# Attention: one exponential per row of 2304 scores in place of three of 768, with the row's sum taken from it

## The chip, the cores and the metric

The kernel runs on one core of one Trainium2 chip. The core has five engines that run side by side and meet only through semaphores: TensorE (PE in the profile; PEld is its weight load), VectorE (DVE), ScalarE (ACT), GpSimd (POOL) and SyncE (SP, which here only issues DMAs). Times are device microseconds (us) of one execution. The kernel before takes 2926.85 us, the median of three runs (2924.36 to 2929.19). Every duration below comes from one further execution, the profiled one, which took 2926.82 us; its instructions span 2925.24 us of it.

## The reference

One transformer block on a 48 x 48 grid of tokens (2304 tokens) with 768 channels, 12 heads of 64 channels, in fp32:

```python
xn = layernorm(x, ln1_g, ln1_b)
q, k, v = split(xn @ qkv_w + qkv_b)                 # per head: 2304 x 64
attn = (q * scale) @ k.T + rel_h + rel_w            # per head: 2304 x 2304, two relative-position terms
out  = softmax(attn, axis=-1) @ v
x = x + out @ proj_w + proj_b
x = x + gelu(layernorm(x, ln2_g, ln2_b) @ mlp_w1 + mlp_b1) @ mlp_w2 + mlp_b2
```

The softmax of a query row takes the maximum of its 2304 scores, the exponential of each score less that maximum, and the sum of the 2304 exponentials; the output of the row is divided by this sum at the end.

## The kernel before

The program is four phases one after the other: QKV with the relative-position products, attention, projection with the second norm, MLP. The change is in `phase_attention` alone.

**Groups and steps.** Attention walks through 72 groups: for each of 12 heads, 6 chunks of 384 queries. A group is three tiles of 128 queries (`qt` = 0, 1, 2), and each tile has 2304 keys, handled as three pieces of 768 (`c` = 0, 1, 2). So a group has nine steps, s = 3 qt + c. Every engine runs the same loop over groups and steps (`groups`, line 673), each with its own body `step(g, p, s)`, and the bodies hold in program order what that engine does in that step. There is no planner: the order on each engine is the order of the code, and semaphore counts keep the engines together. Three things run at once, shifted by a fixed number of steps (`earlier(g, p, s, lag)`, line 687):

- Scores of step n: POOL adds the two relative terms into `bias` (line 786), PE multiplies queries and keys into one of two `score_ps` buffers (L820), DVE adds bias and scores into `probs` and takes the piece's maximum on the way (L869). After the third piece of a tile DVE forms the tile's negated maximum (L883).
- Exponentials, three steps behind (lag 3): ACT turns a piece of `probs` into exponentials in place (L931), and its accumulator gives the sum of that piece into `sums`.
- Transposes, eleven steps behind (lag 11), and products, twelve behind: in each step PE transposes two blocks of 128 keys (three transposes for each block, L832) into two of three `turn_ps` buffers; ACT copies each block out as the high part `pT_hi` (L919), DVE forms the low part `pT_lo` as the block less its high part (L879), and one step later PE multiplies values by both parts (L845) into `out_ps`.

Within a step ACT does the two copies first and then the exponential. DVE does the maximum first, then the two low parts, then what else the step has. PE does scores, then the two blocks of transposes, then four products of the step before.

**The waits that matter.** Block kt may be transposed only when the low part of block kt - 3 is done, since they share a buffer (`wait(pe, lo_done, TT * g2 + kt - 2)`, line 830). In step u the blocks are 2u and 2u + 1; so the second block of a step waits for the low part of the first block of the step before. A low part waits for its copy (`hi_done`, line 878), a copy for its transposes (`turned`, line 917). At u = 0, 3 and 6 PE waits for the exponentials of the pieces that it is about to transpose (line 828). ACT waits for the tile's maximum before an exponential (line 929).

**Once in a group.** At s = 2 ACT copies the finished `out_ps` to `oT` (L923). At s = 4 PE, ahead of its scores, multiplies `oT` by a fold matrix in six small matmuls (L813), and DVE scales the result by the reciprocal of the row sums (L890, L892). At s = 4 DVE also adds up the nine partial sums of the group before into `total` (three per row, L896), and at s = 5 it takes the reciprocal (L900). SP then stores the group's output.

Of the kernel before, what the change touches and what calls it, by code (L numbers as in the profile page):

```python
# [14 lines left out]
P = 128  # L15
# [26 lines left out]
def wait(eng, sem, value):  # L42

    if isinstance(value, int) and value <= 0:
        return
    eng.wait_ge(sem, value)
# [585 lines left out]
def phase_attention(nc, io, con, scr, front, nxt):  # L632
# [9 lines left out]
    with ExitStack() as ctx:  # L642
# [6 lines left out]
        pT_lo = [n_.sb(f"pT_lo{i}", [P, CH], F32R) for i in range(6)]  # L649
        mx = [n_.sb(f"max{i}", [P, 3]) for i in range(6)]  # L650
        nmax = [n_.sb(f"negmax{i}", [P, 1]) for i in range(6)]
        sums = [n_.sb(f"sums{i}", [P, 3, 3]) for i in range(2)]
        total = [n_.sb(f"total{i}", [P, 3]) for i in range(2)]
        rinv = [n_.sb(f"rinv{i}", [P, 3]) for i in range(2)]
        oT = [n_.sb(f"oT{i}", [P, CH]) for i in range(2)]
# [39 lines left out]
        def none(g):  # L695
            return isinstance(g, int) and not 0 <= g < GROUPS

        with nc.Block() as block:
# [94 lines left out]
            @block.tensor  # L793
            def _(pe):
                def step(g, p, s):
                    n, qt, c = 9 * g + s, s // 3, s % 3
                    bank = score_ps[(p + s) % 2]
                    if s == 0 and not none(g):
                        pe.wait_ge(q_in[p], 32 * (g // 2) + 32)
                        wait(pe, k_in, 64 * (g // NCH))  # L800
                    if isinstance(g, int) and g == 0 and s == 0:
                        pe.wait_ge(front["k_first"], 64)
                    if not none(g):
                        wait(pe, added, n - 1)
                    if s == 6 and not none(g - 2):
                        pe.wait_ge(normed, g - 1)
                    if s == 4 and not none(g - 2):

                        pe.wait_ge(oT_done, g - 1)
                        if none(g):  # L810
                            wait(pe, added, 9 * GROUPS)
                        for t in range(3):
                            last = pe.matmul(bank[:, t // 2, CH + HD * (t % 2):CH + HD * (t % 2 + 1)],  # L813
                                             oT[p][:, t * P:(t + 1) * P], con["fold"][:, :], start=True, stop=True)
                        last.then_inc(folded, 1)
                    if not none(g):
                        slot = ((g // NCH) % 2) * 2 * TOK
                        for part in range(2):
                            for j in range(2):
                                last = pe.matmul(bank[:, j, 0:CH], qg[p][:, qt * P:(qt + 1) * P],  # L820
                                                 keys[:, ds(slot + (part * TOK + c * KEYS + j * CH), CH)],
                                                 start=(part == 0), stop=(part == 1))
                        last.then_inc(scored, 1)
                    turn = earlier(g, p, s, 11)
                    if turn:
                        g2, p2, u = turn
                        if u % 3 == 0:
                            pe.wait_ge(exped, 9 * g2 + 6 + u // 3 + 1)
                        for kt in (2 * u, 2 * u + 1):
                            wait(pe, lo_done, TT * g2 + kt - 2)  # L830
                            for t in range(3):
                                last = pe.transpose(turn_ps[kt % 3][:, t * P:(t + 1) * P],  # L832
                                                    probs[3 * p2 + t][:, kt * P:(kt + 1) * P], con["ident"][:, :])
                            last.then_inc(turned, 1)
                    product = earlier(g, p, s, 12)
                    if product:
                        g2, p2, u = product
                        if u % 3 == 0:
                            pe.wait_ge(v_in[u // 3], 16 * (g2 // NCH) + 16)
                        if u == 0:  # L840
                            wait(pe, oT_done, g2)
                        for kt in (2 * u, 2 * u + 1):
                            pe.wait_ge(lo_done, TT * g2 + kt + 1)
                            for q, part in enumerate((pT_hi, pT_lo)):
                                last = pe.matmul(out_ps[:, 0:CH], values[:, kt, :], part[kt % 6][:, :],  # L845
                                                 start=(kt == 0 and q == 0), stop=(kt == TT - 1 and q == 1))
                            last.then_inc(multiplied, 1)

                groups(pe, step)

            @block.vector
            def _(v):
# [10 lines left out]
                def step(g, p, s):  # L863
                    n, qt, c = 9 * g + s, s // 3, s % 3
                    bank = score_ps[(p + s) % 2]
                    tile = 3 * p + qt
                    score_waits(g, p, s)
                    if not none(g):
                        v.tensor_tensor_reduce(  # L869
                            out=probs[tile][:, c * KEYS:(c + 1) * KEYS].rearrange("p (a b) -> p a b", b=CH),  # L870
                            in0=bank[:, :, 0:CH], in1=bias[c][:, :].rearrange("p (a b) -> p a b", b=CH),
                            scale=1.0, scalar=LOWEST, op0=ALU.add, op1=ALU.max,
                            accum_out=mx[tile][:, c:c + 1]).then_inc(added, 1)
                    turn = earlier(g, p, s, 11)
                    if turn:
                        g2, p2, u = turn
                        for kt in (2 * u, 2 * u + 1):
                            v.wait_ge(hi_done, TT * g2 + kt + 1)
                            v.tensor_tensor(pT_lo[kt % 6][:, :], turn_ps[kt % 3][:, 0:CH],  # L879
                                            pT_hi[kt % 6][:, :].bitcast(F32), ALU.subtract).then_inc(lo_done, 1)  # L880
                    if c == 2 and not none(g):
                        v.wait_ge(added, n + 1)
                        v.tensor_reduce(nmax[tile][:, :], mx[tile][:, :], axis=AX.X, op=ALU.max,  # L883
                                        negate=True).then_inc(maxed, 1)
                    if s == 4 and not none(g - 2):
                        v.wait_ge(inverted, 2 * g - 2)
                        if not none(g - 4):
                            v.wait_ge(o_out[p], 16 * ((g - 2) // 2))
                        v.wait_ge(folded, g - 1)
                        v.tensor_tensor(o[p][:, 0:2, :], bank[:, 0, CH:512].rearrange("p (t d) -> p t d", d=HD),  # L890
                                        rinv[p][:, 0:2].unsqueeze(2).to_broadcast([P, 2, HD]), ALU.mult)
                        v.tensor_scalar(o[p][:, 2, :], bank[:, 1, CH:CH + HD], rinv[p][:, 2:3], None,  # L892
                                        ALU.mult).then_inc(normed, 1)
                    if s == 4 and not none(g - 1):
                        v.wait_ge(exped, 9 * g)
                        v.tensor_reduce(total[1 - p][:, :], sums[1 - p][:, :, :], axis=AX.X,  # L896
                                        op=ALU.add).then_inc(inverted, 1)
                    if s == 5 and not none(g - 1):
                        v.wait_ge(inverted, 2 * g - 1)
                        v.reciprocal(rinv[1 - p][:, :], total[1 - p][:, :]).then_inc(inverted, 1)  # L900
                    if isinstance(g, int) and g == GROUPS and s >= 3:

                        at = slice((s - 3) * C, (s - 2) * C)
                        v.wait_ge(nxt["w_split"], s - 2)
                        v.tensor_tensor(nxt["w_lo"][:, at], w_raw[:, at],
                                        nxt["w_hi"][:, at].bitcast(F32), ALU.subtract).then_inc(nxt["w_lo_done"], 1)
# [4 lines left out]
            def _(act):  # L911
                def step(g, p, s):
# [12 lines left out]
                    if exp:  # L925
                        g2, p2, s2 = exp
                        qt, c = s2 // 3, s2 % 3
                        tile = 3 * p2 + qt
                        act.wait_ge(maxed, 3 * g2 + qt + 1)
                        at = probs[tile][:, c * KEYS:(c + 1) * KEYS]  # L930
                        act.activation(at, at, ACT.Exp, bias=nmax[tile][:, 0:1],  # L931
                                       accum_out=sums[p2][:, qt, c:c + 1]).then_inc(exped, 1)
                    if isinstance(g, int) and g == GROUPS and s >= 3:

                        act.wait_ge(nxt["w_in"], 16)
# [593 lines left out]
```

## Time and profile before

| | |
|---|---|
| median of three runs | 2926.85 us |
| profiled execution | 2926.82 us, span 2925.24 us |
| attention, first to last exponential | 462.9 to 1839.2 us |
| busy over the whole span | PE 2850.9 us (97%), PEld 2809.1 (96%), DVE 1958.4 (67%), ACT 1566.8 (54%), POOL 1235.5 (42%) |
| ACT in attention, ACTIVATE alone | L931: 648 of 939 ns, L919: 1296 of 489 ns |
| granted TensorE clock, mean of the span | 0.992 |

A row of the timeline gives the start in us from the span's start, the length in us, the engine, the line of the kernel, the operation, the tensors (out<-in), and how many instructions were merged into the row (x6); in brackets stands the idle time of the engine just before it and the instruction that ended that idle time. Instructions on one engine can overlap a little: the next starts while the last is still writing. A row of the stage view gives a stretch A:B, its length, then busy time and count for PE, PEld, DVE, ACT and POOL, the granted clock, the DMA share and GB/s. A row of the groups gives line, engine, operation, tensors, shape, count, busy us, mean ns of one, and idle time before with what ended it. In attention the engines' own idle time says little: an engine that waits for PE each step costs nothing as long as PE itself never waits.

### The profile page before, as it was taken

How to read it: one execution, taken by the hardware profiler on the slowest of the kernel's cores; microseconds unless marked ns; L12 is line 12 of the kernel's file. 1: busy time of each engine (PE TensorE's matmuls, PEld its weight loads, DVE VectorE, ACT ScalarE, POOL GpSimd, SP SyncE). 2: the span in 40 equal slices, each digit the busy share in tenths (PEclk: the TensorE clock that was granted, in tenths of full speed). 3: DMA queues.
4: the chain of work that ended last, by engine and by line, in shares of the span. 5: the costliest groups of instructions: out<-in, count | busy, mean ns of one | idle time of the engine just before them, and what ended most of it. 6: DMA issues, size and time to landing. Idle time of an engine off the chain costs nothing. (4 is left out here: it accounts for less than half of the span.)

```text
span 2925.2 us, 61685 instructions
## 1 busy us (share of the span) xinstructions
PE 2850.9 (97%) x18036; PEld 2809.1 (96%) x18036; DVE 1958.4 (67%) x4320; ACT 1566.8 (54%) x3444; POOL 1235.5 (42%) x1467
## 2 busy tenths in 40 slices
PE   6999998999999999999999999898999999999999
PEld 6999987999999999999999999798999999999999
DVE  7632226999999999999999999675434444443443
ACT  4433226888888888888888888533111111111110
POOL 3200006777777777777777777353000001000000
PEclk9999999999999999999999999999999999999999
DMA  4568785123132231231231310497210115110101
GB/s 156 189 193 245 233 240 158 27 67 71 24 72 48 45 71 35 61 71 27 66 72 24 71 37 20 143 302 233 85 35 33 48 48 206 69 48 32 48 17 49
DMA packets 259262, 272.07 MB, mean 93 GB/s; under 512 B 98241, under 2 KB 228801, under 8 KB 256001
## 3 DMA queue, kind: packets, MB, share of 16 engines
q1 hardware_dynamic: 249872, 229.99, 27.3%
q0 software_dynamic: 9328, 41.29, 4.5%
q8 instruction: 35, 0.57, 0.1%
q14 instruction: 27, 0.21, 0.0%
HBM read 172.36 MB, written 98.87 MB: 93 GB/s over the span
## 5 line engine op out<-in xcount | busy, mean ns | idle before, releaser
L786 POOL TENSOR_TENSOR pr_o<-rel 128x384 f32<-128x384 f32 x864 | 707.9, 841 | 239.2 <-DVE max L869 208.4
L919 ACT ACTIVATE pT_hi<-turn_ps 128x384 fp32r<-128x384 f32 x1296 | 565.8, 489 | 190.0 <-PE turn_ps L832 190.0
L879 DVE TENSOR_TENSOR pT_lo<-turn_ps,pT_hi 128x384 fp32r<-128x384 f32 x1296 | 659.9, 551 | 4.0 <-ACT pT_hi L919 2.9
L931 ACT ACTIVATE probs<-probs,negmax 128x768 f32<-128x768 f32 x648 | 608.2, 939 | 8.7 <-DVE negmax L883 8.7
L820 PE MATMUL score_ps<-keys,queries 128*128 (+1 forms) x2592 | 571.8, 342 | 12.0 <-PEq L200 7.2
L832 PE MATMUL turn_ps<-ident,probs 128*128 128x128 f32 x3888 | 531.8, 273 | 3.0 <-DVE pT_lo L879 2.8
L845 PE MATMUL out_ps<-pT_hi,values 128*128 128x384 f32 x1296 | 490.1, 378 | 0.1
L832 PEld LDWEIGHTS turn_ps<-ident,probs 128*128 128x128 f32 x3888 | 463.7, 140 | 27.6 <-DVE pT_lo L879 5.4
L820 PEld LDWEIGHTS score_ps<-keys,queries 128*128 128x128 f32 x2592 | 461.0, 189 | 15.7 <-issue 8.3
L869 DVE CUSTOM_DVE_ANT_0 probs<-score_ps,pr_o 128x768 f32<-128x768 f32 x432 | 411.8, 953 | 93.0 <-POOL pr_o L786 51.4
L845 PE MATMUL out_ps<-pT_lo,values 128*128 128x384 f32 x1296 | 435.7, 336 | 0.0
L786 POOL TENSOR_TENSOR bias<-rel 128x384 f32<-128x384 f32 x432 | 353.8, 840 | 102.5 <-DVE max L869 102.5
L1375 ACT ACTIVATE pr_o<-ml_h_ps,ml_b 128x384 f32<-128x384 f32 x96 | 55.7, 582 | 497.7 <-PE ml_h_ps L1193 497.7
L1296 POOL COPY ml_b<-mlp_b 128x3 f32<-128x3 f32 x16 | 5.5, 346 | 676.7 <-ACT pr_o L1375 664.0
L845 PEld LDWEIGHTS out_ps<-pT_lo,values 128*128 128x128 f32 x1296 | 246.6, 190 | 0.0
L845 PEld LDWEIGHTS out_ps<-pT_hi,values 128*128 128x128 f32 x1296 | 245.1, 189 | 0.5 <-DVE pT_lo L879 0.4
L360 PE MATMUL qkv_ps<-xT_hi,keys 128*128 (+1 forms) x864 | 234.8, 343 | 7.6 <-DVE keys L520 6.9
L1397 DVE TENSOR_TENSOR ml_acc<-ml_acc,ml_o_ps 128x384 f32<-128x384 f32 x192 | 106.4, 554 | 192.8 <-PE ml_o_ps L1343 192.8
L1408 DVE CAST ml_h_hi<-pr_o 128x384 fp32r<-128x384 f32 x144 | 52.3, 363 | 272.1 <-ACT pr_o L1375 272.1
L869 DVE CUSTOM_DVE_ANT_0 probs<-score_ps,bias 128x768 f32<-128x768 f32 x216 | 206.3, 955 | 25.1 <-PE score_ps L820 12.5
L360 PEld LDWEIGHTS qkv_ps<-xT_hi,keys 128*128 128x128 f32 x864 | 161.0, 192 | 8.6 <-issue 3.8
L1193 PE MATMUL ml_h_ps<-ml_xT,keys 128*128 128x384 f32 x864 | 156.1, 338 | 7.8 <-ACT pr_o L1375 7.8
(142 smaller groups left out, 4830.3 us busy)
## 6 DMA issues: line engine op xcount, KB each, us to landing
qk_parts<-qkv_parts SPq DMA_DIRECT2D x72, 384.0 KB, 2.8
keys<-qk_parts SPq DMA_DIRECT2D x48, 576.0 KB, 8.9
ml_raw<-in_w_up SPq DMA_DIRECT2D x16, 1152.0 KB, 6.1
ml_raw<-in_w_down SPq DMA_DIRECT2D x16, 1152.0 KB, 5.4
rel_q<-qk_parts POOLq DMA_DIRECT2D x48, 288.0 KB, 4.7
v_parts<-qkv_parts SPq DMA_DIRECT2D x36, 384.0 KB, 3.6
queries<-qk_parts SPq DMA_DIRECT2D x144, 96.0 KB, 2.4
values<-v_parts SPq DMA_DIRECT2D x36, 384.0 KB, 3.5
```

The source lines that it names most:

```text
L360: last = pe.matmul(ps[oc][:, 0:CH], wt[:, w0:w0 + P], xt[:, k, ds(ch * CH, CH)], start=(k == 0 and q == 0), stop=(k == KC - 1 and q == 2))
L786: last = pool.tensor_tensor(bias[c][:, half * CH:(half + 1) * CH].rearrange("p (a h w) -> p a h w", h=BH, w=BW), rows, cols, ALU.add)
L820: last = pe.matmul(bank[:, j, 0:CH], qg[p][:, qt * P:(qt + 1) * P], keys[:, ds(slot + (part * TOK + c * KEYS + j * CH), CH)], start=(part ...
L832: last = pe.transpose(turn_ps[kt % 3][:, t * P:(t + 1) * P], probs[3 * p2 + t][:, kt * P:(kt + 1) * P], con["ident"][:, :])
L845: last = pe.matmul(out_ps[:, 0:CH], values[:, kt, :], part[kt % 6][:, :], start=(kt == 0 and q == 0), stop=(kt == TT - 1 and q == 1))
L869: v.tensor_tensor_reduce(out=probs[tile][:, c * KEYS:(c + 1) * KEYS].rearrange("p (a b) -> p a b", b=CH), in0=bank[:, :, 0:CH], in1=bias[c ...
L879: v.tensor_tensor(pT_lo[kt % 6][:, :], turn_ps[kt % 3][:, 0:CH], pT_hi[kt % 6][:, :].bitcast(F32), ALU.subtract).then_inc(lo_done, 1)
L919: act.activation(pT_hi[kt % 6][:, :], turn_ps[kt % 3][:, 0:CH], ACT.Copy).then_inc(hi_done, 1)
L931: act.activation(at, at, ACT.Exp, bias=nmax[tile][:, 0:1], accum_out=sums[p2][:, qt, c:c + 1]).then_inc(exped, 1)
L1193: last = pe.matmul(bank[:, 0:CH], w[:, w0:w0 + P], xT[:, part, k, :], start=(k == 0 and q == 0), stop=(k == KC - 1 and q == 2))
L1375: act.activation(y[f][:, :], h_ps[f][:, 0:CH], ACT.Gelu, bias=b1[(j // 3) % 2][:, f:f + 1]).then_inc(gelu, 1)
L1397: v.tensor_tensor(at, at, o_ps[r % 3][:, 0:CH], ALU.add).then_inc(added, 1)
```

## The change

`phase_attention` now issues one exponential per tile of 128 queries, over all 2304 scores, in the step in which it issued the first of three before (s = 3, 6, and 0 of the next group). The accumulator of that one instruction is the row's whole sum and goes straight into `total`; `sums` and DVE's addition at s = 4 are gone. The counts follow: `exped` grows by 3 in a group in place of 9, `inverted` by 1 in place of 2. PE waits for exponentials only at u = 0, for all three tiles of the group. DVE's reciprocal at s = 5 waits for `exped`. A new wait keeps ACT from writing `total` before the reciprocal of two groups earlier has read it.

```diff
-        sums = [n_.sb(f"sums{i}", [P, 3, 3]) for i in range(2)]
...
-                        if u % 3 == 0:
-                            pe.wait_ge(exped, 9 * g2 + 6 + u // 3 + 1)
+                        if u == 0:
+                            pe.wait_ge(exped, 3 * g2 + 3)
...
                     if s == 4 and not none(g - 2):
-                        v.wait_ge(inverted, 2 * g - 2)
+                        v.wait_ge(inverted, g - 1)
...
-                    if s == 4 and not none(g - 1):
-                        v.wait_ge(exped, 9 * g)
-                        v.tensor_reduce(total[1 - p][:, :], sums[1 - p][:, :, :], axis=AX.X,
-                                        op=ALU.add).then_inc(inverted, 1)
                     if s == 5 and not none(g - 1):
-                        v.wait_ge(inverted, 2 * g - 1)
+                        v.wait_ge(exped, 3 * g)
                         v.reciprocal(rinv[1 - p][:, :], total[1 - p][:, :]).then_inc(inverted, 1)
...
-                        act.wait_ge(maxed, 3 * g2 + qt + 1)
-                        at = probs[tile][:, c * KEYS:(c + 1) * KEYS]
-                        act.activation(at, at, ACT.Exp, bias=nmax[tile][:, 0:1],
-                                       accum_out=sums[p2][:, qt, c:c + 1]).then_inc(exped, 1)
+                        if c == 0:
+                            act.wait_ge(maxed, 3 * g2 + qt + 1)
+                            if qt == 0:
+                                wait(act, inverted, g2 - 1)
+                            act.activation(probs[tile][:, :], probs[tile][:, :], ACT.Exp, bias=nmax[tile][:, 0:1],
+                                           accum_out=total[p2][:, qt:qt + 1]).then_inc(exped, 1)
```

## Rows read from the trace of the kernel before

**Rows 1.** Busy time by engine from 480 to 1840 us, the steady part of attention.
```profile
480.00:1840.00 1360.00, 1359.79 (x9348) 1337.11 (x9347) 1251.61 (x3041) 1166.30 (x2625) 1037.90 (x1267) 1.00 0.22 51
```

**Rows 2.** What PE's transposes (line 832) waited for: us, times.
```profile
  DVE pT_lo L879: 8.2, 17
```

**Rows 3.** ScalarE's groups of instructions by shape: copies and exponentials.
```profile
L931 ACT ACTIVATE probs<-probs,negmax 128x768 f32<-128x768 f32 x648 | 608.2, 939 | 8.7 <-DVE negmax L883 8.7
...
L919 ACT ACTIVATE pT_hi<-turn_ps 128x384 fp32r<-128x384 f32 x1296 | 565.8, 489 | 190.0 <-PE turn_ps L832 190.0
...
L1359 ACT ACTIVATE pr_w_hi<-ml_raw 128x768 fp32r<-128x768 f32 x48 | 40.3, 839 | 66.5 <-PE ml_o_ps L1343 61.4 <-DMA ml_raw<-in_w_up 3.6 <-DMA ml_raw<-in_w_down 1.5
...
L504 ACT ACTIVATE keys<-qkv_raw 128x2304 fp32r<-128x2304 f32 x1 | 2.1, 2132 | 0.1
```

**Rows 4.** Timeline of the drain of attention, step 0 behind the last group.
```profile
1834.62 0.96 ACT L931 ACTIVATE probs<-probs,negmax 128x768 f32<-128x768 f32 x1
...
1835.55 0.88 ACT L919 ACTIVATE pT_hi<-turn_ps 128x384 fp32r<-128x384 f32 x2
...
1836.08 1.02 DVE L879 TENSOR_TENSOR pT_lo<-turn_ps,pT_hi 128x384 fp32r<-128x384 f32 x2 [0.65 <-ACT pT_hi L919]
...
1836.69 0.31 PEld L832 LDWEIGHTS turn_ps<-ident,probs 128*128 128x128 f32 x3 [0.33 <-DVE pT_lo L879]
...
1837.00 0.42 PE L845 MATMUL out_ps<-pT_hi,values 128*128 128x384 f32 x1
```

**Rows 5.** Timeline of steps 6, 7 and 8 of one group.
```profile
1213.14 0.82 PE L832 MATMUL turn_ps<-ident,probs 128*128 128x128 f32 x6
...
1213.66 0.87 ACT L919 ACTIVATE pT_hi<-turn_ps 128x384 fp32r<-128x384 f32 x2 [0.29 <-PE turn_ps L832]
...
1214.42 0.94 ACT L931 ACTIVATE probs<-probs,negmax 128x768 f32<-128x768 f32 x1
...
1215.71 0.88 ACT L919 ACTIVATE pT_hi<-turn_ps 128x384 fp32r<-128x384 f32 x2 [0.27 <-PE turn_ps L832]
...
1216.45 1.02 DVE L879 TENSOR_TENSOR pT_lo<-turn_ps,pT_hi 128x384 fp32r<-128x384 f32 x2
...
1217.08 0.75 PEld L832 LDWEIGHTS turn_ps<-ident,probs 128*128 128x128 f32 x6
...
1217.64 0.96 DVE L869 CUSTOM_DVE_ANT_0 probs<-score_ps,bias 128x768 f32<-128x768 f32 x1 [0.17 <-PE score_ps L820]
...
1217.83 0.42 PE L845 MATMUL out_ps<-pT_hi,values 128*128 128x384 f32 x1
```

**Rows 6.** Timeline of steps 0, 1 and 2 of the next group.
```profile
1219.31 0.82 PE L832 MATMUL turn_ps<-ident,probs 128*128 128x128 f32 x6
...
1219.91 0.87 ACT L919 ACTIVATE pT_hi<-turn_ps 128x384 fp32r<-128x384 f32 x2 [0.34 <-PE turn_ps L832]
1220.67 0.94 ACT L931 ACTIVATE probs<-probs,negmax 128x768 f32<-128x768 f32 x1
...
1223.25 0.75 PEld L832 LDWEIGHTS turn_ps<-ident,probs 128*128 128x128 f32 x6
```

**Rows 7.** Timeline of steps 3, 4 and 5, with the fold ahead of step 4.
```profile
1225.50 0.82 PE L832 MATMUL turn_ps<-ident,probs 128*128 128x128 f32 x6
...
1226.85 0.78 PE L813 MATMUL score_ps<-fold,oT 128*128 128x64 f32 x6
...
1228.82 0.87 ACT L919 ACTIVATE pT_hi<-turn_ps 128x384 fp32r<-128x384 f32 x2 [0.69 <-PE turn_ps L832]
...
1230.12 0.75 PEld L832 LDWEIGHTS turn_ps<-ident,probs 128*128 128x128 f32 x6
```

**Rows 8.** DVE's addition of the partial sums: duration ns min/median/max.
```profile
L896 DVE TENSOR_REDUCE total<-sums x72: 152/153/156, 481.5 to 1843.1; 128x3 f32<-128x9 f32 x72
```

**Rows 9.** Timeline of the fill: the first group's last tile and the first transposes.
```profile
472.46 0.94 ACT L931 ACTIVATE probs<-probs,negmax 128x768 f32<-128x768 f32 x1 [1.91 <-DVE negmax L883]
...
474.51 0.76 PEld L832 LDWEIGHTS turn_ps<-ident,probs 128*128 128x128 f32 x6
```

## The prediction

> **What bounds the kernel now.** I read the stage view first, because a share over the whole span mixes four phases. In the steady part of attention PE is busy for 1359.79 of 1360.00 us at a granted clock of 1.00, DVE for 1251.61 (92%), ACT for 1166.30 (86%) [rows 1]. So PE sets the pace there, and whatever ACT saves is worth nothing unless PE waits for ACT. Next I asked what PE's transposes waited for: in all of attention DVE's low parts held them 17 times, 8.2 us together [rows 2]; the middle of the phase has 0.21 us of idle PE left for that [rows 1], so these waits lie in its fill and drain. The groups then give ACT's prices [rows 3], and the timelines show how much room there is between the engines: ACT idles about 0.3 us ahead of each pair of copies, waiting for PE [rows 5], and DVE about 0.17 us ahead of a maximum.
>
> So attention can hardly gain. The question is whether one long exponential makes PE wait where three short ones did not.
>
> **The change part by part.**
>
> *The long exponential.* An exponential of 768 columns lasts 939 ns; copies of 768 and of 2304 columns last 839 and 2132 ns [rows 3], so 1536 more columns cost 1293 ns (0.842 ns each). What counts is how long ACT is held up: in the drain, where ACT does not wait, a pair of copies starts 1835.55 - 1834.62 = 0.93 us behind an exponential's start, the read of its accumulator included [rows 4]. So the long one holds ACT for 0.93 + 1.29 = 2.22 us. Three short ones held it for 2.79 us; ACT is freed of 0.57 us per tile, 216 x 0.57 = 123 us in all, and none of it is on the path, as PE is busy throughout. But those 2.22 us now come in one piece, and a step of PE takes only some 2.06 us, 0.9 of which ACT needs for copies.
>
> Bounds of the 2.22: below, the 2304-column copy taken as it stands, which leaves out the 0.10 us by which an exponential exceeds a copy at 768 columns: 2.12. Above, no saving at all: 2.79. I take 2.22, since the slope comes from a row of just this width.
>
> *What the delay sets off.* The drain of before shows the chain: copies start late at 1835.55, DVE waits for them 0.65 us and starts the low parts at 1836.08, and PE's weight load for the second block of transposes waits 0.33 us and starts at 1836.69 [rows 4]. From the start of the copies to that weight load is 1836.69 - 1835.55 = 1.14 us. Undisturbed, the second block's load comes 0.37 us behind the first's (six loads in 0.75 us, the last one 0.14 long: spacing 0.122, times three). PE wins a little back: from that load to the first product it is 1837.00 - 1836.69 = 0.31 us in the drain, and 1217.83 - (1217.08 + 0.37) = 0.38 us undisturbed [rows 5]. So the loss is the delay of the load less 0.07 us.
>
> Step 6 to 8: exponential at 1214.42, next copies at 1214.42 + 2.22 = 1216.64 instead of 1215.71 (0.93 late), load possible at 1216.64 + 1.14 = 1217.78; planned at 1217.08 + 0.37 = 1217.45 [rows 5]. Delay 0.33, loss 0.26 us.
>
> Step 0 to 2: 1220.67 + 2.22 + 1.14 = 1224.03 against 1223.25 + 0.37 = 1223.62 [rows 6]. Delay 0.41, loss 0.34 us. It is larger because the copies of step 0 started 0.60 us behind the transposes (1219.31 to 1219.91), those of step 6 0.52 (1213.14 to 1213.66).
>
> Step 3 to 5: the exponential of step 2 is gone, so copies can start at 1225.50 + 0.52 = 1226.02 and the exponential, 0.76 later as in step 6, at 1226.78; then 1226.78 + 2.22 + 1.14 = 1230.14, against 1230.12 + 0.37 = 1230.49 [rows 7]. The fold ahead of step 4 gives ACT the time; 0.35 us are left, loss nothing. If the cover of the fold were gone, this one would cost as much as the others.
>
> Does the delay end there? The low parts of step 7 start 0.71 us late (1216.64 + 0.53 = 1217.17, not 1216.45). DVE's next maximum had 0.17 us of idle time [rows 5], so it comes 0.54 late, of which PE's own loss covers 0.26; the rest melts over the next two steps. The maximum is not urgent: PE may run two score buffers ahead. So a loss repeats, but does not grow.
>
> *Sum.* 72 x 0.26 + 71 x 0.34 = 18.7 + 24.1 = 42.8 us (the last step 0 lies in the drain).
>
> *Fill and drain.* In the fill PE's first transposes now need the whole last tile: 472.46 + 2.22 + 0.09 (end of the accumulator's read) + 0.06 = 474.83, not 474.51 [rows 9]: +0.3. In the drain the copies of 1835.55 start at 1836.84, so +1.3, and two later steps lose their exponentials and with them a wait like that 0.33 each (less 0.07): -0.5. Together about +1 us.
>
> *Edits at nothing.* DVE's addition, 72 x 0.153 = 11 us [rows 8], lies on an engine with 8% to spare; it goes, and DVE is late by 0.1 us less at step 5. The wait of the reciprocal at step 5 is for an exponential issued five steps earlier. The new wait of ACT for `inverted` is for a reciprocal seven steps old; if it ever held, the copies of the next step are queued behind it and PE would stand, but seven steps are 14 us. PE's waits at u = 3 and 6 go, and held nothing. PE's wait at u = 0 becomes one for the tile issued two steps before: done at 1220.67 + 2.22 + 0.09 + 0.06 = 1223.04, needed at 1223.25 [rows 6]; it fits by 0.21 us, and had it not, the 0.34 us of the same step would partly cover it. No DMA moves.
>
> ACT is idle ahead of its copies until PE delivers, with 14% to spare in the stage [rows 1, 5], and is no bound that grouping could lift. The Trainium skill (Perfetto Trace Analysis, Optimizing Scalar/DVE Operations) says that grouping into larger operations helps if the engine is saturated, while breaking instructions up may help if it is not but causes bubbles elsewhere. By its first half the 123 us would count; by its second the change goes the wrong way, and the rows speak for the second.
>
> **Against the time.** The profiled execution took 2926.82 us, the median is 2926.85, so the two need no correction: 2926.8 + 42.8 + 1 = 2970.6, say 2971 us.
>
> **Rivals.**
>
> *PE is not held up.* The third `turn_ps` buffer and PE's queue may absorb the delay. The point from which it decides: at step 6 the load is in time if ACT is held no longer than 2.22 - 0.26 = 1.96 us, at step 0 than 1.88. For it: PE waited nowhere in 1360 us [rows 1], and the planned load times rest on evenly spaced rows. Against it: 1.96 would need 0.67 ns a column where the rows give 0.842, and the drain shows PE waiting in just this way. Then only fill and drain are left, and the freed ACT could at most take away the waits that are there: 2926.8 + 1 or less, 2927 us.
>
> *The third exponential holds PE too.* DVE has 1251.61 us of work in 1360; the steps behind the long exponentials add waits of about 0.7, 0.8 and 0.2 us in a group, and step 4 has its scaling on top. A group takes 19.2 us: three steps from 6 to 0 take 1219.31 - 1213.14 = 6.17, from 0 to 3 1225.50 - 1219.31 = 6.19, and with the fold in them, from 2 to 5, 1230.12 - 1223.25 = 6.87 [rows 5 to 7]. So the stretch holds 70.8 groups, DVE works 17.7 us in each, and with the waits needs 17.7 + 1.7 = 19.4 of 19.2 + 0.6. It fits by 0.4. If it does not, a delay from step 4 reaches step 6 or 7, and each group loses a third time, some 0.3 us: 72 x 0.3 = 22 us more, 2993 us. For it: the small margin; against it: 0.35 us of room at step 5.
>
> *No fixed part is saved.* ACT is held 2.79 us: step 6 loses 0.83, step 0 0.91, step 3 0.57 - 0.35 - 0.07 = 0.15: 59.8 + 64.6 + 10.8 + 1 = 136 us, 3063 us. Against it: the 2304-column row.
>
> **How the numbers follow.** My forecast 0.70, no hold-up 0.11, the third exponential 0.15, no saving 0.04. The forecast's own range: 2.12 us on ACT gives 72 x 0.16 + 71 x 0.24 + 1 = 30 (2956); 0.60 us for all copies gives 143 x 0.34 + 1 = 50 (2976), 0.52 for all 143 x 0.26 + 1 = 38 (2965). With the third exponential and some more, the range of 8 in 10 reaches to 3002; downward I go to 2944, since a slack that rows place to 0.1 us moves the sum by 143 x 0.1 = 14 us. A measurement tells 0.2% (5.9 us) from no change. Faster by more than that needs time that PE does not have to give: 0.02. Within it: most of the no hold-up case, 0.09. Slower: 0.89.
>
> **What would show it.** The after profile should have L931 once per tile (216) at about 2.23 us, pairs of copies right behind it without idle time, DVE's low parts waiting for `pT_hi` in steps 7, 1 and slightly 4, PE's loads of line 832 waiting about 0.3 to 0.4 us for DVE in steps 8 and 2 and not in step 5, and ACT's busy share lower. A group should take 19.8 us rather than 19.2. I am wrong if PE shows no wait in those steps, if it waits in step 5 or 6 as well, or if the exponential is not near 2.2 us.

## The result: 1.8% slower

The changed kernel takes 2979.79 us (median of four runs, 2977.45 to 2982.57) against 2928.02 us of the kernel before (four runs, 2924.36 to 2931.93). The ratio is 1.0177, with a 95% interval of 1.0159 to 1.0195: 52 us slower. The forecast was 2971 us, 44 us slower than its own base of 2926.8, with a range of 2944 to 3002. The span of the profiled execution grew by 2977.8 - 2925.2 = 52.6 us, and its granted clock is 0.993 against 0.992, so the clock has no part in it.

The same stretch of attention after the change (columns as in [rows 1]: PE, PEld, DVE, ACT, POOL, clock):

```profile
480.00:1840.00 1360.00, 1351.19 (x9008) 1283.61 (x9007) 1194.59 (x2868) 1011.11 (x1706) 1007.94 (x1232) 1.00 0.22 51
```

ACT fell from 1166.30 to 1011.11 us, as it was meant to. But PE got through 9008 matmuls where it had done 9348: the stretch holds fewer groups. Matmul records overlap and are modelled, so PE's busy time hides most of its waits; the weight loads show them better, 1283.61 us busy against 1337.11.

Two groups of the page before the change, DVE's low parts and PE's weight loads for the transposes (count | busy, mean ns | idle time before, and what ended it):

```profile
L879 DVE TENSOR_TENSOR pT_lo<-turn_ps,pT_hi 128x384 fp32r<-128x384 f32 x1296 | 659.9, 551 | 4.0 <-ACT pT_hi L919 2.9
...
L832 PEld LDWEIGHTS turn_ps<-ident,probs 128*128 128x128 f32 x3888 | 463.7, 140 | 27.6 <-DVE pT_lo L879 5.4
```

The groups that answer to these and to [rows 3], after the change:

```profile
L914 ACT ACTIVATE pT_hi<-turn_ps 128x384 fp32r<-128x384 f32 x1296 | 581.3, 491 | 353.5 <-PE turn_ps L831 341.6
L878 DVE TENSOR_TENSOR pT_lo<-turn_ps,pT_hi 128x384 fp32r<-128x384 f32 x1296 | 659.6, 550 | 91.3 <-ACT pT_hi L914 90.5
...
L831 PEld LDWEIGHTS turn_ps<-ident,probs 128*128 128x128 f32 x3888 | 461.3, 140 | 66.5 <-DVE pT_lo L878 42.5
...
L928 ACT ACTIVATE probs<-probs,negmax 128x2304 f32<-128x2304 f32 x216 | 480.0, 2222 | 9.9 <-DVE negmax L882 9.9
```

The chain stands in these four lines: the exponential lasts 2222 ns; DVE's low parts now wait 90.5 us for ACT's copies (2.9 before), and PE's weight loads 42.5 us for the low parts (5.4 before). ACT itself idles more than before, 341.6 us waiting for PE (190.0 before). The engine that was relieved waits longer, and the one that sets the pace waits too.

The waits of PE's weight loads (waiter, ended by: us, times, longest). Before, from 480 to 1840 us, there is one line:

```profile
PEld turn_ps L832 <- DVE pT_lo L879: 0.9, 3, 0.3
```

After, from 480 to 1890 us, there are three, and the second is one that the forecast did not have:

```profile
PEld turn_ps L831 <- DVE pT_lo L878: 38.1, 143, 0.5
PEld score_ps L819 <- issue: 15.6, 34, 0.5
PEld turn_ps L831 <- ACT probs L928: 1.0, 1, 1.0
```

143 waits for DVE are two in each group. The program writes out the first four groups and runs the other 68 in a loop, two groups in a pass; every engine ends a pass with a branch back to the loop's start. 34 is the number of passes. "issue" means that the engine waited for nothing that the profile shows. The one wait for the exponential (L928) lies at 1889.75 us, in the drain.

The timeline of steps 6 to 8 of a group in the middle of a pass of the loop, in answer to [rows 4, 5]:

```profile
1223.30 2.22 ACT L928 ACTIVATE probs<-probs,negmax 128x2304 f32<-128x2304 f32 x1
...
1225.41 0.20 ACT L928 ACTIVATION_READ_ACCUMULATOR probs<-probs,negmax 128x1 f32 x1
...
1225.50 0.87 ACT L914 ACTIVATE pT_hi<-turn_ps 128x384 fp32r<-128x384 f32 x2
...
1225.96 0.42 PEld L831 LDWEIGHTS turn_ps<-ident,probs 128*128 128x128 f32 x3
...
1226.02 1.02 DVE L878 TENSOR_TENSOR pT_lo<-turn_ps,pT_hi 128x384 fp32r<-128x384 f32 x2 [0.59 <-ACT pT_hi L914]
...
1226.63 0.31 PEld L831 LDWEIGHTS turn_ps<-ident,probs 128*128 128x128 f32 x3 [0.24 <-DVE pT_lo L878]
```

and PE's weight loads of step 8 of a group that ends a pass, with the first step of the next:

```profile
1205.76 0.42 PEld L831 LDWEIGHTS turn_ps<-ident,probs 128*128 128x128 f32 x3
1206.44 0.31 PEld L831 LDWEIGHTS turn_ps<-ident,probs 128*128 128x128 f32 x3 [0.25 <-DVE pT_lo L878]
...
1207.18 0.19 PEld L844 LDWEIGHTS out_ps<-pT_lo,values 128*128 128x128 f32 x1
1207.86 0.65 PEld L819 LDWEIGHTS score_ps<-keys,queries 128*128 128x128 f32 x4 [0.49 <-issue]
1208.49 0.75 PEld L831 LDWEIGHTS turn_ps<-ident,probs 128*128 128x128 f32 x6
```

The copies start at 1225.50 with no idle time ahead, 2.20 us behind the start of the exponential; DVE waits 0.59 us for them; and the six loads of a step fall apart into three and three, the second three late. From the copies to the late load it is 1226.63 - 1225.50 = 1.13 us, where the drain of before gave 1.14. At the end of a pass the weight loads then stand idle for another 0.49 us ahead of the next scores.

Step 5, where the long exponential of step 3 would have hit, in answer to [rows 7]:

```profile
1216.54 2.22 ACT L928 ACTIVATE probs<-probs,negmax 128x2304 f32<-128x2304 f32 x1
...
1218.74 0.87 ACT L914 ACTIVATE pT_hi<-turn_ps 128x384 fp32r<-128x384 f32 x2
...
1219.26 1.02 DVE L878 TENSOR_TENSOR pT_lo<-turn_ps,pT_hi 128x384 fp32r<-128x384 f32 x2
...
1219.78 0.75 PEld L831 LDWEIGHTS turn_ps<-ident,probs 128*128 128x128 f32 x6
```

The six loads stand in one piece. By the chain's 1.13 us the second three could have started at 1218.74 + 1.13 = 1219.87, and they were due at 1219.78 + 0.37 = 1220.15, so some 0.28 us were left. Step 3, which has the fold behind it, lasts 2.64 us in both kernels where other steps last about 2.06; that is the time that ACT had here.

To set terms against terms I took the length of each step from the timeline, from the start of a step's first score matmul to that of the next step's, as means over 66 to 69 groups of the loop (in us; "branch" is step 8 where a pass of the loop ends, "no branch" where it does not; before and long_q2 differ by less than 0.02 between the two, and the mean of both stands there):

| step | before | after | long_q1 | long_q2 | edge_s5 | two_2112 | two_1920 |
|---|---|---|---|---|---|---|---|
| 0 | 2.063 | 2.134 | 2.132 | 2.056 | 2.091 | 2.130 | 2.108 |
| 2 | 2.062 | 2.335 | 2.057 | 2.336 | 2.295 | 2.175 | 2.062 |
| 5 | 2.061 | 2.063 | 2.065 | 2.057 | 2.064 | 2.067 | 2.069 |
| 6 | 2.059 | 2.056 | 2.055 | 2.063 | 2.056 | 2.052 | 2.051 |
| 8, no branch | 2.059 | 2.287 | 2.295 | 2.063 | 2.330 | 2.129 | 2.050 |
| 8, branch | 2.059 | 2.595 | 2.595 | 2.063 | none here | 2.423 | 2.259 |
| whole group | 19.202 | 19.938 | 19.666 | 19.466 | 19.742 | 19.611 | 19.355 |

A group takes 0.736 us more, 72 x 0.736 = 53 us: step 2 gives 0.27, step 8 gives 0.23 without the branch and another 0.31 every other time, step 0 gives 0.07. All other steps are as before within 0.01 us.

### The profile page after: what moved, and what is told of

It is laid out like the page before. It is cut to its first block and busy times, and to the rows that moved or that the text cites. A ratio compares the mean times of both kernels' runs of the same rounds, so it can differ in the third digit from the quotient of the medians.

```text
span 2977.8 us, 60505 instructions
## 1 busy us (share of the span) xinstructions
PE 2890.6 (97%) x18036; PEld 2802.1 (94%) x18036; DVE 1943.6 (65%) x4248; ACT 1449.6 (49%) x2580; POOL 1234.5 (41%) x1467
## 5 line engine op out<-in xcount | busy, mean ns | idle before, releaser
L914 ACT ACTIVATE pT_hi<-turn_ps 128x384 fp32r<-128x384 f32 x1296 | 581.3, 491 | 353.5 <-PE turn_ps L831 341.6
L878 DVE TENSOR_TENSOR pT_lo<-turn_ps,pT_hi 128x384 fp32r<-128x384 f32 x1296 | 659.6, 550 | 91.3 <-ACT pT_hi L914 90.5
L831 PE MATMUL turn_ps<-ident,probs 128*128 128x128 f32 x3888 | 562.3, 274 | 7.8 <-DVE pT_lo L878 3.0
L831 PEld LDWEIGHTS turn_ps<-ident,probs 128*128 128x128 f32 x3888 | 461.3, 140 | 66.5 <-DVE pT_lo L878 42.5
L928 ACT ACTIVATE probs<-probs,negmax 128x2304 f32<-128x2304 f32 x216 | 480.0, 2222 | 9.9 <-DVE negmax L882 9.9
```

The source lines that it names most:

```text
L831: last = pe.transpose(turn_ps[kt % 3][:, t * P:(t + 1) * P], probs[3 * p2 + t][:, kt * P:(kt + 1) * P], con["ident"][:, :])
L914: act.activation(pT_hi[kt % 6][:, :], turn_ps[kt % 3][:, 0:CH], ACT.Copy).then_inc(hi_done, 1)
L928: act.activation(probs[tile][:, :], probs[tile][:, :], ACT.Exp, bias=nmax[tile][:, 0:1], accum_out=total[p2][:, qt:qt + 1]).then_inc(exped, 1)
```

## The experiments

Twelve runs, in three sets of four; each set shares its runs of the kernel before (medians 2925.6, 2929.2 and 2925.6 us), and the ratios, like the losses in us, are to these. The theory: ACT, held by one long exponential, copies one step later too late; DVE's low part follows; PE's second block of transposes two steps later waits for it; and where a pass of the loop ends behind such a wait, more is lost. The rivals were that the loss needs all three long exponentials together, that each one costs a share, and that fewer and larger exponentials or the changed waits cost by themselves.

**One long exponential in a group.** Three kernels have it for one tile only and keep three of 768 for the others, with `sums` and DVE's addition as before (unused partial sums are zero):

```diff
+    PIECES = {0: LONG, 1: SHORT, 2: SHORT}     # long_q0; long_q1 and long_q2 have LONG at 1 and at 2
...
+                        for k, (at_step, a, b) in enumerate(PIECES[qt]):
+                            if c == at_step:
+                                act.wait_ge(maxed, 3 * g2 + qt + 1)
+                                at = probs[tile][:, a:b]
+                                act.activation(at, at, ACT.Exp, bias=nmax[tile][:, 0:1],
+                                               accum_out=sums[p2][:, qt, k:k + 1]).then_inc(exped, 1)
```

> Only the first tile of a group (exponential at step 3) has the long exponential; the other two tiles keep three of 768. Theory: its delayed copies fall in step 4, where PE's fold gives ACT 0.6 us more, so PE never waits in step 5: 2927 us, within 3 us of before. Rival (DVE or ACT is short of time only when all three tiles are long): also no loss. Rival (each long exponential costs its share of the 52 us): 2928 + 17 = 2945 us.

> Only the second tile (exponential at step 6) has the long exponential. Theory: PE waits for DVE in step 8, 0.23 us net in each of 72 groups (17 us), and, as that step ends in the loop's branch in every other group, its sequencer isn't ahead and 0.3 us more is lost there 34 times (11 us), 0.07 us in step 0 (5 us): 2928 + 33 = 2961 us, with 34 waits of some 0.5 us in the weight loads of step 0 that no engine ended. Rival (no cost at the loop's branch by itself): 2945 us. Rival (short of time only when all three are long): 2928 us.

> Only the third tile (exponential at step 0 of the next group) has the long exponential. Theory: PE waits for DVE in step 2, 0.27 us net in each of 72 groups, nothing at the loop's branch, which comes after step 8: 2928 + 20 = 2948 us, and no waits of some 0.5 us in step 0. Rival (equal shares): 2945 us with waits in step 0. Rival (short of time only when all three are long): 2928 us.

Measured: long_q0 2932.98 us, ratio 1.0021 (1.0011 to 1.0031); long_q1 2957.05, 1.0105 (1.0087 to 1.0124); long_q2 2945.18, 1.0065 (1.0047 to 1.0083). The second and third tile alone cost 31 and 20 us, together 51 of the 52, so the loss does not need all three, and the shares are not equal. The places are those of the theory. The weight loads' waits from 480 to 1840 us, of long_q1:

```profile
PEld turn_ps L835 <- DVE pT_lo L882: 17.1, 69, 0.3
PEld score_ps L822 <- issue: 15.8, 35, 0.6
```

and of long_q2:

```profile
PEld turn_ps L835 <- DVE pT_lo L882: 20.2, 70, 0.3
```

Each has one wait for DVE in a group, and only long_q1, whose wait is in the last step of a pass, has the waits at the branch. The step table shows the same: step 8 and 0 for long_q1, step 2 for long_q2, to within 0.01 us the figures of the changed kernel.

long_q0 missed: 6 us by the ratio (7 by the medians) where I had expected none. Steps 5 and 8 are as before, but step 6 takes 2.129 us instead of 2.059. DVE's timeline of long_q0, from step 4 to the second block of step 6:

```profile
1215.20 1.02 DVE L882 TENSOR_TENSOR pT_lo<-turn_ps,pT_hi 128x384 fp32r<-128x384 f32 x2 [0.19 <-ACT pT_hi L924]
...
1216.53 0.15 DVE L899 TENSOR_REDUCE total<-sums 128x3 f32<-128x9 f32 x1
1216.60 0.94 DVE L872 CUSTOM_DVE_ANT_0 probs<-score_ps,bias 128x768 f32<-128x768 f32 x1
...
1217.47 1.01 DVE L882 TENSOR_TENSOR pT_lo<-turn_ps,pT_hi 128x384 fp32r<-128x384 f32 x2
```

Step 5's first low part ends at 1217.47 + 0.55 = 1218.02, and the loads of step 6 (first at 1217.61, second block due 0.37 later at 1217.98) come out a little stretched: six in 0.78 us here and in 0.85 us one group earlier, where an undisturbed step takes 0.75. Two things in this kernel differ from the changed one. The third tile still has a short exponential in step 2; it pushes the copies of step 3, and the long exponential behind them, later, so that the copies of step 4 start 1.06 us behind their transposes on average, where it is 0.84 in the changed kernel. And DVE still adds the partial sums at step 4, which puts its next maximum off by 0.07 us (1216.53 to 1216.60 above). No run separates the two. So long_q0 shows that the room at step 5 and 6 is as small as the third rival of the prediction had it, but not that the changed kernel uses it up: there step 6 is as before.

**Shorter pieces.** Three kernels have two exponentials per tile, in the first two of its three steps, cut at 1152, 1920 and 2112 scores, with two partial sums that DVE adds:

```diff
-    PIECES = {0: LONG, 1: SHORT, 2: SHORT}
+    PIECES = {q: [(0, 0, CUT), (1, CUT, 2304)] for q in range(3)}     # CUT = 1152, 1920, 2112
```

> Every tile has two exponentials of 1152 scores, in the first two of its three steps, with two partial sums per row that DVE adds. Theory: ACT is held 0.93 + 0.32 = 1.25 us at a time, under the 1.9 us from which PE waits, so the whole loss goes: 2927 us (2924 to 2930). Rival (the loss comes from the changed waits for whole tiles, or from fewer and larger exponentials as such): at least a third of the 52 us stays, 2945 us or more.

> Every tile has an exponential of 2112 scores and one step later one of 192, with two partial sums that DVE adds. Theory: ACT is held 0.93 + 1.13 = 2.06 us at a time, 0.16 less than with 2304, so the losses of 0.23 us (step 8) and 0.27 us (step 2) shrink to 0.07 and 0.11 us: 72 x 0.18 = 13 us, and up to 16 us at the branch if a short wait exposes it too: 2941 to 2957 us. Rival (a loss in proportion to the piece's length, no threshold): 2112/2304 of 52 us, 2975 us.

> Every tile has an exponential of 1920 scores and one step later one of 384. Theory: ACT is held 0.93 + 0.97 = 1.90 us at a time; the losses of 0.07 us (step 8) and 0.11 us (step 2) at 2.06 us end at about 1.99 and 1.95, so PE never waits and the branch costs nothing either: ratio 1.000, 2928 us. Rival (no threshold, in proportion to length): 1.0102 x 1920/2112, some 27 us over before.

Measured: two_1152 2926.09 us, ratio 1.0003 (0.9993 to 1.0013): all of the loss is gone, though the exponentials are still larger and fewer than before and PE still waits for whole pieces, now of 1152. The changed kernel's own wait for the whole tile, at u = 0, was never the last in the loop (its only wait for ACT lies in the drain). PE's loads waited twice for DVE from 480 to 1840 us:

```profile
PEld turn_ps L835 <- DVE pT_lo L882: 1.3, 2, 1.0
```

two_2112: 2960.46, 1.0102 (1.0085 to 1.0119), 31 us, where 13 to 29 were expected and 47 by the rival. Step 8 without the branch is 0.07 us longer than before and step 2 0.11, as expected; and the branch costs its full 0.3 us even behind this short wait. two_1920: 2937.11, 1.0033 (1.0022 to 1.0045), where 1.000 was expected. Half of that was right: step 2 and step 8 without the branch are as before, so PE no longer waits for DVE there. The other half was not, for the branch still costs. All waits of its loads from 520 to 1830 us:

```profile
PEld score_ps L822 <- issue: 12.2, 33, 0.4
```

The last step of a pass in two_1920, down to the first loads of the next:

```profile
1225.62 1.90 ACT L936 ACTIVATE probs<-probs,negmax 128x1920 f32<-128x1920 f32 x1
...
1227.50 0.87 ACT L922 ACTIVATE pT_hi<-turn_ps 128x384 fp32r<-128x384 f32 x2
...
1228.28 0.75 PEld L835 LDWEIGHTS turn_ps<-ident,probs 128*128 128x128 f32 x6
...
1230.05 0.65 PEld L822 LDWEIGHTS score_ps<-keys,queries 128*128 128x128 f32 x4 [0.40 <-issue]
```

ACT is held 1227.50 - 1225.62 = 1.88 us. With the chain's 1.13 the second block can be loaded from 1228.63, and it is due at 1228.28 + 0.37 = 1228.65: the wait is only just met. In two_2112 ACT is held 2.04 us. So the waits for DVE begin at a length between 1.88 and 2.04 us; the sum under the prediction's first rival had put that point at 1.88 to 1.96. And the cost at the branch sets in before PE's transposes wait measurably.

The exponentials of all runs lie on one line. From two_1152, two_1920 and two_2112:

```profile
L936 ACT ACTIVATE probs<-probs,negmax 128x1152 f32<-128x1152 f32 x432 | 543.7, 1258 | 9.3 <-DVE negmax L886 9.3
```

```profile
L936 ACT ACTIVATE probs<-probs,negmax 128x1920 f32<-128x1920 f32 x216 | 410.5, 1901 | 9.3 <-DVE negmax L886 9.3
```

```profile
L936 ACT ACTIVATE probs<-probs,negmax 128x2112 f32<-128x2112 f32 x216 | 445.3, 2062 | 9.3 <-DVE negmax L886 9.3
```

With 939 ns at 768 and 2222 at 2304 the slope is 1283 / 1536 = 0.835 ns a column, and 0.835 x 768 = 641 leaves 298 ns that do not grow. The Trainium skill (ScalarE: Activation LUTs, What ACT_TABLE_LOAD costs) gives about 280 ns and 0.833 ns a column for an instruction with a bias per partition; these traces agree, with 298 and 0.835.

**The loop's branch.** Two kernels leave all work as in the changed one. `edge_s5` moves the place where a pass ends from behind step 8 to behind step 5, on every engine that runs the loop; `four` has four groups in a pass. The changed kernel ran once more beside them.

```diff
-            with eng.Fori(LOOP_FROM // 2, GROUPS // 2) as i:
-                for p in range(2):
-                    group(2 * i + p, p)
+            for s in range(6):                                        # edge_s5
+                step(LOOP_FROM, 0, s)
+            with eng.Fori(LOOP_FROM // 2, GROUPS // 2 - 1) as i:
+                for s in range(6, 9):
+                    step(2 * i, 0, s)
+                group(2 * i + 1, 1)
+                for s in range(6):
+                    step(2 * i + 2, 0, s)
...
+            with eng.Fori(LOOP_FROM // 4, GROUPS // 4) as i:          # four
+                for q in range(4):
+                    group(4 * i + q, q % 2)
```

> The changed kernel once more, beside the two that move or thin its loop's branch, so that they share the runs of before: 2980 us, ratio 1.018.

> The changed kernel with the same work in the same order; only the place of the loop's branch moves on all engines, from behind step 8 of every other group to behind step 5, where PE does not wait. Theory (PE's sequencer, stopped at the wait in step 8, isn't ahead when the branch comes): the 0.3 us lost at each of 34 branches go, 11 us: 2969 us, with no 0.5 us waits ahead of step 0's scores; the waits for DVE in steps 8 and 2 stay. Rival (those 0.5 us belong to step 0, its queries, keys or register work, not to the branch): 2980 us, the waits stay in step 0. Rival (the branch costs the same wherever it is): 2980 us, the waits move to step 6.

> The changed kernel with four groups in a pass of the loop in place of two: 17 branches in place of 34, all behind step 8. Theory: half of the branch's cost goes, 17 x 0.31 = 5 us: 2975 us, with 17 long waits ahead of step 0. Rival (they belong to step 0 of every other group): 2980 us and 34 waits.

Measured: after_again 2982.76 us, ratio 1.0177 (1.0160 to 1.0194). edge_s5: 2967.63, 1.0138 (1.0120 to 1.0156), 15 us less than after_again; its group takes 0.196 us less. The waits of its loads from 480 to 1880 us:

```profile
PEld turn_ps L839 <- DVE pT_lo L886: 38.8, 144, 0.7
...
PEld score_ps L827 <- issue: 0.2, 1, 0.2
```

The waits for DVE are all there, those of 0.5 us at the end of a pass are gone, and none came up behind step 5. So they belong to the branch and not to step 0 alone, and the branch behind step 5, where PE has time to spare, costs nothing (step 5: 2.064 us).

`four` took 3034.14 us, ratio 1.0358 (1.0340 to 1.0375), where 2975 was expected. The branch did what was expected: its waits fell to 19 with 8.1 us. But something else came, in 16 of the 17 passes (all but the first): step 1 behind the branch took 1.5 to 8.7 us longer. DVE sat idle there, and a queue that brings instructions had more to do. Of `four`:

```profile
DVE probs L868 <- issue: 42.9, 7, 8.5
```

(waits from 480 to 1930 us; the shorter holds stand under other lines, as a buffer came free meanwhile), and of its page, the DMA queues (packets, MB, share):

```profile
q14 instruction: 109, 0.89, 0.1%
```

The changed kernel has 26 packets and 0.21 MB on q14. From 700 to 1700 us, in the middle of the loop, neither it nor the kernel before has any; `four` has

```profile
q14 instruction: 61, 0.50, 0.2%
```

Whether the long exponential has to do with it was the next question:

> The kernel before with four groups in a pass of the loop in place of two. In the changed kernel this halved the branch's waits but held DVE 17 times, once a pass, for 1.5 to 8.7 us, while the instruction queue q14 carried 109 packets in place of 26. If DVE's longer loop body is fetched anew in each pass, whatever the exponentials: about the same 55 to 60 us here, ratio 1.019, with 100 packets or more. If the stalls need the long exponential: ratio 1.000.

Measured: 3008.77 us, ratio 1.0273 (1.0256 to 1.0290), with

```profile
DVE probs L869 <- issue: 45.2, 10, 8.8
```

(waits from 480 to 1880 us) and 109 packets on q14, 61 of them from 700 to 1700 us. The same kind of waits and the same packets come without any change to the exponentials. So with four groups in a pass instructions are fetched anew in every pass, and that costs the kernel before 83 us, more than the 51 by which `four` is above after_again. That more is fetched, the packets show; that q14 is DVE's, I infer from DVE being the engine held without a releaser. The Trainium skill (Runtime: NRT & Kernel Launch, Instruction fetch mechanics) says that a taken branch whose target is no longer in the engine's small instruction memory, 32 KiB for most engines, forces a fetch before work goes on. These traces agree: 0.89 - 0.21 = 0.68 MB more on q14 in 17 passes is 40 KB a pass, and with two groups in a pass q14 is empty in the middle of the loop.

The step lengths say where the 32 us between the two prices lie. Step 1 is held longer (72 us over all passes against 61 in `four`, in both with five holds of more than 8 us). Step 2 loses another 11 us in before_four, as it takes 3.3 to 3.8 us in six of the passes, and gains 2 in `four`. The rest is mostly what the halved waits at the branch give back in `four`. In one of the six passes PE stands still for 2.27 us until 1024.90; a little later the stage view has

```profile
1026.00:1028.00 2.00, 2.00 (x10) 1.91 (x9) 1.67 (x5) 0.99 (x4) 1.72 (x3) 0.56 0.00 0
```

The granted clock of 0.56 (0.58 in the next 2 us, 1.00 behind that) means that PE ran nearly all of these 4 us at the lower of its two levels, 1.2 GHz.

Last, the branch moved to where it should hurt, behind step 2 of long_q2:

> The long exponential for the third tile alone (2945 us, ratio 1.0065, with PE's waits in step 2 and none at the branch behind step 8), and now the loop's branch moved to behind step 2 of every other group. Theory: the branch now follows a step in which PE waited, so its 0.3 us appears 34 times where there was none: ratio 1.010, about 2956 us, with 34 waits of some 0.5 us ahead of step 3's scores. Rival (the cost belonged to step 8 and 0, not to a branch behind a wait): ratio 1.0065, no such waits.

Measured: 2947.48 us, ratio 1.0067 (1.0050 to 1.0084), where the theory had 1.010. The waits came, but they are small (480 to 1880 us):

```profile
PEld turn_ps L843 <- DVE pT_lo L890: 21.2, 78, 0.9
...
PEld score_ps L830 <- issue: 6.8, 32, 0.2
```

One in each pass, ahead of step 3, of 0.2 us instead of 0.5, and step 3 grew by 0.1 us every other time. So a branch behind a step with a wait does show, but the full 0.3 us of the changed kernel need more: there the branch is followed by step 0, where PE has two more waits, for queries and keys, with counts worked out from the group's number. That these add up with the branch's own time, once PE's instructions are no longer lined up well ahead, would fit these kernels; no run takes this work away, so it stays open.

**ACT's time by itself.** The kernel before, with only the first half of each piece exponentiated; it leaves out the other half of the exponentials, so what it computes is not the block's output:

```diff
-                        at = probs[tile][:, c * KEYS:(c + 1) * KEYS]
+                        at = probs[tile][:, c * KEYS:c * KEYS + CH]
```

> The kernel before with exponentials over the first 384 scores of each piece of 768 only; the other half stay scores. Theory: ACT is relieved of 648 x 0.32 = 209 us, more than the change relieves it of, and none of it is on the path: ratio 1.000 (0.998 to 1.001), 2928 us. Rival (ACT's work sets a part of the pace, so that the change's 123 us had a gain in them that was lost again): 2915 us or less.

Measured: 2925.65 us, ratio 0.9995 (0.9985 to 1.0005). Its stretch, to be set against [rows 1]:

```profile
480.00:1840.00 1360.00, 1359.97 (x9352) 1337.72 (x9351) 1246.99 (x3043) 968.74 (x2626) 1037.89 (x1268) 1.00 0.22 52
```

ACT works 968.74 us instead of 1166.30, less than in the changed kernel, and PE does the same matmuls in the same time. So no gain was hidden in the change that the waits then ate up: time saved on ACT is worth nothing here.

No kernel beats the one before; two_1152 equals it.

## Why the prediction was right, and where it missed

*PE sets the pace, and ACT's saving is worth nothing.* Right, shown by half_exp.

*ACT is held 2.22 us.* 2.20 in the timeline; the exponential lasts 2222 ns, between the bounds of 2.12 and 2.79 and next to the value taken.

*From late copies to PE's load 1.14 us.* 1.13; the drain of before had shown the chain in small, and it repeated itself in the middle of the phase.

*Step 8 loses 0.26 us.* It lost 0.23 where no branch follows (2.287 against 2.059, and 2.295 in long_q1). The 0.02 by which the hold came out shorter, and the 0.01 of the chain, are of the size of the difference.

*Step 2 loses 0.34 us.* It lost 0.27. The mis-sized part is how long behind PE's transposes the copies of step 0 start. I took the 0.60 us of one group for all [rows 6]; in the next group of the same trace it is 1239.06 - 1238.53 = 0.53:

```profile
1238.53 0.82 PE L832 MATMUL turn_ps<-ident,probs 128*128 128x128 f32 x6
...
1239.06 0.87 ACT L919 ACTIVATE pT_hi<-turn_ps 128x384 fp32r<-128x384 f32 x2 [0.28 <-PE turn_ps L832]
```

The two alternate from group to group, and in long_q2 step 2 lasts 2.30 and 2.38 us in turn. One group was too few to read; the mean of the two takes 0.04 off the 0.34, and the same 0.03 as in step 8 is the rest.

*The third exponential loses nothing.* Right: step 5 and step 6 are as before in the changed kernel, and 0.28 us of room were left where 0.35 were forecast. That the room is small, as the third rival held, long_q0 showed.

*The wait at u = 0 fits.* In the loop it was never the last; in the fill it came 0.29 us late, where 0.3 was forecast:

```profile
475.97 0.64 PEld L831 LDWEIGHTS turn_ps<-ident,probs 128*128 128x128 f32 x6 [0.29 <-ACT probs L928]
```

*A loss repeats but does not grow.* The step that failed. The data side of it held, as steps 1, 3, 4 and 7 are as before. But after the wait in step 8 I let PE go on as before, and followed only the data (maxima, low parts, score buffers). What PE lost besides was its lead at the end of a pass: 34 x 0.31 = 10.5 us at the branch, and 72 x 0.07 = 5 us in step 0. Both go down together when the branch moves (edge_s5: step 0 at 2.091, so 0.03 of its 0.07 stay). The prediction does not name the loop's branch, which puts it at nothing. In the trace of before it is free, as no load waits there. It is free while PE has time to spare, and that was the very thing the change took away. Why it costs 0.3 us net behind step 8 and only 0.1 behind step 2 of edge_s2_q2 stays open.

The sum by terms: 72 x 0.27 = 19.4 for step 2, 72 x 0.23 = 16.6 for step 8, 10.5 for the branch, 5 for step 0, which is 51.5 of 52.6 us. The forecast had 24.1, 18.7, nothing and nothing, and 1 us for fill and drain. So the two waits were taken 7 us too large together, and 15 us at the branch and in step 0 were missed. That the total came as near as 8 us is in part luck: one error made up for half of the other.

## What to carry to other kernels

An engine with idle time on average can still hold up the one that sets the pace, if its instruction grows longer than the gap between two deliveries: compare the length of the longest instruction, not the busy share, with the time until its next deadline. Look in the trace of before for a place (fill, drain) where the feared chain already happens, and take its price from there. And once the pacing engine waits at all, look at what its lead had been hiding: here the branch and the step behind it, free before, cost 15 us beside the 36 of the waits.

## What was not expected of the hardware

The loop's branch on PE costs nothing behind a step in which PE has time to spare (before: 2.05 to 2.07 us for step 8 with it and without; edge_s5: 2.064 for step 5). Behind step 8, with a wait that holds PE or is only just met, it costs 0.4 to 0.5 us of idle weight loads and 0.2 to 0.3 us net, even when that wait itself costs no time that the profile shows (two_1920: step 8 without the branch 2.050, with it 2.259). Behind step 2 it was 0.2 us idle and 0.1 net.

Doubling the loop's body cost the kernel before 83 us: 109 packets on the instruction queue q14 in place of 27, and DVE held for up to 8.8 us in 16 of 17 passes. In that run the granted clock from 480 to 1880 us was 0.98 on average, and it fell behind all five of the holds of step 1 that lasted 8.7 to 9.1 us and behind four of the eleven that lasted 2.0 to 2.8 us (to between 0.50 and 0.90 over the next 4 us, against 1.00 behind the others). The changed kernel with its 143 waits of at most 0.5 us kept 1.00.
